# Two graph layers on one core: layer 1's node sums move in among its edge blocks, layer 0's stay behind its last one

### Which function is being tuned?

```python
def _forward(...):                                   # layer 0
    hid = silu(edge_scalars @ fc_w1 * _inv(R))
    w1, w2, w3, w4, w5 = jnp.split(hid @ fc_w2 * _inv(FC_HID), [64, 128, 160, 192], axis=-1)
    es, ev = h_s[edge_src], h_v[edge_src]
    m_s1 = w1 * es * e0
    m_v3 = w5[:, :, None] * jnp.cross(ev, e1[:, None, :]) * _inv(2)
    ...
    agg_s = segment_sum(mid_s, edge_dst) * inv_nn    # agg_v alike
    o_s = agg_s @ lin2_ws * a * _inv(S_MID)          # the node sums
    ...
    return concat([silu(pre_s[:, :64]), (sigmoid(pre_s[:, 64:96])[:, :, None] * pre_v)])
x = _layernorm(x + _L0_gnn_ref(x, node_vec1, src, dst, ...))
x = _layernorm(x + _L1_gnn_ref(x, node_vec1, node_vec1_n2, node_vec1_n3, ..., src, dst, ...))
```

### What does the change do?

Layer 1's node sums of tile t are taken between edge blocks, as soon as no later edge can add to that tile: 23 of 25 tiles inside the loop of edges, which is cut into runs around 23 written-out iterations; the last two follow. If a check of the destinations at run time finds a block too early, the general branch runs instead. Layer 0's list of such iterations is empty: its 25 tiles are summed after its last edge block, all ahead of the gates. Both layers read `acc` directly, with no copy to `stage`; `pre`, `gates`, `base` and the results lie in parts of `acc` that are free by then, `base` no longer goes through HBM, and the norms use `bn_stats`/`bn_aggr`. The final norm is split between ScalarE, GpSimd and VectorE. In the prologue all node columns are loaded at once and kept, the memset of `acc` is in 25 pieces, the stores of the first rows alternate between two buffers, and the tables land by separate semaphores.

```diff
+    loop_nodes = ([], node_at)
...
-        stage = sb("stage", [P, 3, U0 * P])
...
-            looped(pe, n_iter - 1, body, first=2)
-            body(n_iter - 1, last=True)
...
+                with_nodes(pe, n_iter - 1, body, loop_nodes[l])
+                body(n_iter - 1, last=True)
...
+            for t in range(left, n_rows):
+                wait(pe, read, t if t == left else t - 1)
+                node_sums(pe, l, t, bank[6 + t % 2][:, 0:(192, 2 * D)[l]])
...
                     radial(i, 2 * slot)
+                    if node is not None and slot == 0:
+                        pe.wait_ge(e.added, b - 2)
+                        if l == 1:
+                            wait(pe, n2_read, node)
+                        node_sums(pe, l, node, pre_ps if l == 0 else bank[7][:, 0:2 * D])
...
+        def with_nodes(eng, end, body, at):
+            for i in range(2):
+                body(i)
+            a = 2
+            for t, i in enumerate(at):
+                run(eng, a, i, body)
+                body(i, node=t)
+                a = i + 1
+            run(eng, a, end, body)
...
-            pool.memset(acc[:], 0.0).then_inc(acc_zeroed, 1)
-            pool.wait_ge(n0_stored, 16 * n_steps)
+            for t in range(n_rows):
+                pool.memset(tile_of(t, L0), 0.0).then_inc(acc_zeroed, 1)
...
-            with pe.Fori(1, n_steps) as j:
-                pe.wait_ge(n1_in, 32 * j + 32)
-                pe.wait_ge(n1_scaled, j)
-                tile_sums(j, range(NB - 1))
-                turn(j - 1)
-                tile_sums(j, range(NB - 1, NB))
-                linears(j - 1, j + 1)
+            for j in range(n_steps):
+                turn(j)
+                linears(j)
...
-            scale(0)
             gated(0)
-            with dve.Fori(1, n_steps) as j:
-                scale(j)
+            for j in range(1, n_steps):
+                gated(j)
                 collect(j - 1)
```

More of the change, by code:

```diff
@@ L99, in node_steps, with node_iterations @@
     return -(-n_nodes // (NB * P)) | 1
+def node_iterations(n_nodes, n_edges, n_iter, n_rows):
+    at = []
+    for t in range(n_rows // P):
+        edges_before = -(-(t + 1) * P * n_edges // n_nodes) + 2 * ITER
+        i = max(2, 1 + -(-edges_before // ITER), at[-1] + 1 if at else 2)
+        if i > n_iter - 2:
+            break
+        at.append(i)
+    return at
 def gnn_kernel(nc, ins, out, n_nodes, n_edges):
@@ L129, in gnn_kernel @@
         rel = sb("rel", [P, n_pairs, 4])
-        first = sb("first", [1, n_tiles], I32)
+        first = sb("first", [1, n_pairs], I32)
         shift = sb("shift", [P, n_pairs])
@@ L164, in gnn_kernel @@
[L164 to L168, removed]
+        xs = sb("xs", [S, n_steps, NB * P])
+        xv = sb("xv", [96, n_steps, NB * P])
+        x_rows = sb("x_rows", [P, 2, NB, D])
+        z_all = sb("z", [P, 2, NB, D])
+        z = [z_all[:, s] for s in range(2)]
+        h_out = sb("h_out", [P, NB, D])[:]
@@ L169, in gnn_kernel @@
+        flat_prod = prod[:].rearrange("p q h c -> p (q h c)")
+        flat_rows = rows[:].rearrange("p q h c -> p (q h c)")
+        zz = flat_prod[:, 0:NB * 2 * D].rearrange("p (t c) -> p t c", t=NB)
         zz_s = zz[:, :, 0:2 * S].rearrange("p t (m c) -> p t m c", m=2)
         zz_v = zz[:, :, 2 * S:2 * D].rearrange("p t (m c) -> p t m c", m=2)
[L171 to L174, removed]
@@ L175, in gnn_kernel, with tile_of, unit, step_of @@
-        gates = sb("gates", [P, NB, 96])
+        o = NB * 2 * D
+        tv = flat_prod[0:96, o:o + NB * 2 * P].rearrange("p (t m n) -> p t m n", t=NB, m=2)
+        ts = flat_rows[:, 0:NB * P].rearrange("p (t n) -> p t n", t=NB)
+        def tile_of(t, layer):
+            return acc[:, t * layer.units * P:(t + 1) * layer.units * P]
+        def unit(layer, t, u):
+            return tile_of(t, layer).rearrange("p (n u) -> p n u", u=layer.units)[:, :, u]
+        def step_of(j):
+            return acc[:, j * NB * U0 * P:(j + 1) * NB * U0 * P].rearrange("p (t c) -> p t c", t=NB)
@@ L176, in gnn_kernel @@
+        pre = [step_of(j)[:, :, 0:192] for j in range(n_steps)]
+        gates = [step_of(j)[:, :, 192:288] for j in range(n_steps)]
+        base = []
+        for t in range(n_rows):
+            a = max(t * U0 * P + 288, n_pad * U1)
+            while a + D <= (t + 1) * U0 * P:
+                base.append(acc[:, a:a + D])
+                a += D
+        assert len(base) >= n_rows
+        result = [tile_of(t, L1)[:, 0:D] for t in range(n_rows)]
         coef = sb("coef", [P, n_steps, 3, NB])
@@ L275, in looped, with run @@
                     body(i)
+        def run(eng, a, b, body):
+            if b == a + 1:
+                body(a)
+            elif b > a:
+                with eng.Fori(a, b) as i:
+                    body(i)
+        def with_nodes(eng, end, body, at):
+            for i in range(2):
+                body(i)
+            a = 2
[4 more added lines that the diff above has]
+            run(eng, a, end, body)
         def spread(ap, axis, n):
@@ L315, in gnn_kernel @@
         ones = setup[0:1, o + 6:o + 6 + P]
+        o += 6 + P
+        bound = setup[0:1, o:o + n_pairs]
+        o += n_pairs
+        late = setup[0:1, o:o + n_pairs]
+        o += n_pairs
+        late_max = setup[0:1, o:o + 1]
+        flag_far = setup[0:1, o + 1:o + 2]
+        flag_late = setup[0:1, o + 2:o + 3]
+        first_i = flat_rows[0:1, 0:n_tiles].bitcast(I32)
         half = n_tiles // 2
-        assert half <= 512 and n_tiles <= ITER and o + 6 + P <= Q * 2 * L0.pn
+        assert half <= 512 and n_tiles <= ITER and o + 3 <= Q * 2 * L0.pn and n_tiles <= Q * 2 * D
         first_bc = [bank[7][:, 0:half], bank[6][:, 0:half]]
-        tables = [(dst_i, ins["dst"]), (first[0:1, :], ins["first"]), (iota[:], ins["iota"]),
-                  (ident[:], ins["ident"]), (attr[:], ins["attr"]), (coef[:], ins["coef"])]
         c0 = INV_SQRT(64) * INV_SQRT(16)
@@ L345, in step_rows, with row_scale @@
             return dram.rearrange("(j t p) c -> j p t c", t=NB, p=P)
[L347 to L394, removed]
+        def row_scale(table, t, m):
+            return table[:, t // NB, m, t % NB:t % NB + 1]
         class Link:
@@ L594, in every_window, with body @@
                     placed(slot)
-            def body(i, last=False):
+            def body(i, last=False, node=None):
                 begun = not isinstance(i, int) or i > 0
@@ L600, in body @@
                     radial(i, 2 * slot)
+                    if node is not None and slot == 0:
[3 more added lines that the diff above has]
+                        node_sums(pe, l, node, pre_ps if l == 0 else bank[7][:, 0:2 * D])
+                    if node is not None and slot == 1 and l == 0:
+                        pe.wait_ge(n1_scaled, node + 1)
                     if not general and begun:
@@ L613, in edge_tensor @@
             mix(0)
-            looped(pe, n_iter - 1, body, first=2)
-            body(n_iter - 1, last=True)
             if general:
+                looped(pe, n_iter - 1, body, first=2)
+                body(n_iter - 1, last=True)
                 every_window(n_pairs - 1, 1)
-            else:
+                pe.wait_ge(e.added, n_pairs * n_win)
+                left = 0
+            else:
+                with_nodes(pe, n_iter - 1, body, loop_nodes[l])
+                body(n_iter - 1, last=True)
                 block_placed(n_pairs - 2, 0)
@@ L621, in edge_tensor, with node_sums @@
                 block_placed(n_pairs - 1, 1)
+                pe.wait_ge(e.added, n_pairs)
+                left = len(loop_nodes[l])
+            read = (n1_scaled, n2_read)[l]
+            for t in range(left, n_rows):
+                wait(pe, read, t if t == left else t - 1)
+                node_sums(pe, l, t, bank[6 + t % 2][:, 0:(192, 2 * D)[l]])
+        def node_sums(pe, l, t, o):
+            if l == 0:
+                pe.wait_ge(weights_scaled, len(scaled) + len(signed))
+                x = slice(t % NB * P, t % NB * P + P)
+                pe.matmul(o[:, 0:96], xs[:, t // NB, x], self0[0:S, 0:96], start=True, stop=False)
+                pe.matmul(o[:, 96:192], xv[:, t // NB, x], self0[0:96, 96:192], start=False, stop=False,
+                          skip_group_check=True)
+                for u in range(3):
+                    pe.matmul(o[:, 96:192], unit(L0, t, u), r0[:, R0A + 96 * u:R0A + 96 * u + 96], start=False,
+                              stop=False, skip_group_check=True)
+                for u in range(3, 6):
+                    b, n = R0B + 192 * (u - 3), 192 if u < 5 else 96
+                    pe.matmul(o[:, 0:n], unit(L0, t, u), r0[:, b:b + n], start=False, stop=False,
+                              skip_group_check=True)
+                pe.matmul(o[:, 96:192], unit(L0, t, 6), r0[:, R0C:R0C + 96], start=False,
+                          stop=True, skip_group_check=True)
+                pe.matmul(o[:, 0:96], unit(L0, t, 7), r0[:, R0D:R0D + 96], start=False,
```

(227 more changed lines are left out.)

260 lines of the change are left out of this document (81 added, 179 removed).

### Where does the old version spend its time?

One profiled execution on the slowest core, in us unless ns is written; L12 is line 12 of the kernel. 1 busy time (PEld: TensorE's weight loads), 2 busy tenths in 40 slices (PEclk: granted clock), 3 DMA queues, 4 the chain that ended last, 5 costly groups with the idle time before them and its releaser, 6 DMA issues.

```text
span 2414.7 us, 47246 instructions
## 1 busy us (share of the span) xinstructions
PE 2047.8 (85%) x11139; PEld 1228.9 (51%) x11139; DVE 1364.5 (57%) x4273; ACT 512.9 (21%) x1297; POOL 1578.4 (65%) x1635
## 2 busy tenths in 40 slices
PE   5788888888888888788977988888989889898887
PEld 4343433333334334348875555555555555555586
DVE  5666666666666666661444555555555555555534
ACT  0122212112212122112222222222222222222222
POOL 3777777777777777761105777777777777777700
PEclk9888888888888888876777888888788887878888
DMA  3333333333333333330112222222222222222201
GB/s 125 96 92 92 92 92 92 92 93 92 92 92 92 93 92 92 92 90 15 54 41 67 70 71 70 70 70 70 70 70 71 70 70 70 71 70 70 76 22 41
DMA packets 148462, 184.57 MB, mean 76 GB/s; under 512 B 60181, under 2 KB 105653, under 8 KB 148186
## 3 DMA queue, kind: packets, MB, share of 16 engines
q0 software_dynamic: 77568, 132.49, 21.1%
q1 hardware_dynamic: 70282, 51.70, 7.4%
q10 hardware_dynamic: 592, 0.12, 0.0%
HBM read 175.86 MB, written 8.19 MB: 76 GB/s over the span
## 4 chain that ended last, share of the span: by engine, by line
DMA 26%; PE 21%; issue 19%; POOL 16%; DVE 14%; DVEq 2%; SPq 1%; POOLq 0%; ACTq 0%; ACT 0%
DMA rows<-h_rows,idx 23%; POOL rows L472 16%; DVE prod L651 8%; DMA edge_in<-in_edge 3%; PE ps L554 3%; DVE prod L647 2%; PE ps L530 2%; PE ps L964 2%; PE ps L913 2%; PE ps L544 2%; PE ps L909 1%; PE ps L548 1%; PE ps L968 1%; DVEq L660 1%; PE ps L563 1%
## 5 line engine op out<-in xcount | busy, mean ns | idle before, releaser
L472 POOL DMA_INDIRECT rows<-h_rows,idx x1616 | 1530.1, 947 | 612.2 <-issue 387.8
L647 DVE TENSOR_TENSOR prod<-ps,rows 128x256 f32<-128x256 f32 x808 | 339.7, 420 | 506.4 <-DMA rows<-h_rows,idx 285.9
L651 DVE TENSOR_TENSOR prod<-ps,rows 128x288 f32<-128x288 f32 (+1 forms) x1616 | 574.2, 396 | 0.0
L486 ACT ACTIVATE hidden<-ps 128x128 f32<-128x128 f32 (+1 forms) x808 | 244.6, 329 | 1419.4 <-PE ps L530 546.0
L563 PE MATMUL ps<-sel,stage 128*128 128x96 f32 (+2 forms) x2828 | 426.8, 284 | 82.7 <-DVE acc L664 62.0
L563 PEld LDWEIGHTS ps<-sel,stage 128*128 128x128 f32 (+2 forms) x2828 | 375.2, 192 | 211.0 <-DVE acc L664 98.1
L548 PE MATMUL ps<-weights,hidden 128*128 128x192 f32 x1616 | 444.6, 406 | 31.0 <-DVE prod L651 29.2
L554 PE MATMUL ps<-prod,whot 128*32 128x416 f32 (+1 forms) x3232 | 411.7, 588 | 0.8 <-issue 0.8
L548 PEld LDWEIGHTS ps<-weights,hidden 128*128 128x128 f32 x1616 | 306.9, 225 | 185.4 <-ACT hidden L486 73.5
L664 DVE TENSOR_TENSOR acc<-acc,ps 128x256 f32 (+1 forms) x404 | 156.6, 388 | 266.4 <-issue 255.5
L544 PE MATMUL ps<-weights,hidden 64*128 64x224 f32 x1616 | 288.4, 436 | 14.5 <-DVE prod L651 14.0
(11 more groups left out here) (119 smaller groups left out, 1039.2 us busy)
## 6 DMA issues: line engine op xcount, KB each, us to landing
edge_in<-in_edge SPq DMA_DIRECT2D x101, 256.0 KB
rows<-h_rows,idx POOLq DMA_INDIRECT x1616
edge_in<-in_edge SPq DMA_DIRECT2D x202, 20.0 KB
h_rows<-h_out SPq DMA_DIRECT2D x10, 400.0 KB, 2.7
idx<-in_src SPq DMA_DIRECT2D x202, 4.0 KB
x_rows<-in_x_rows SPq DMA_DIRECT2D x5, 400.0 KB
base_rows<-base SPq DMA_DIRECT2D x5, 400.0 KB, 3.5
x_rows<-base_rows SPq DMA_DIRECT2D x5, 400.0 KB, 3.3
```

Of the source, the lines that this page charges most:

```text
L472: pool.indirect_dma_start(out=rows[:, q, h], out_offset=None, in_=h_dram[l], in_offset=bass.IndirectOffsetOnAxis(ap=idx[:, par, 2 * q + h: ...
L486: act.activation(hidden[:, q * wide:(q + 1) * wide], hid_ps[:, q * wide:(q + 1) * wide], ACT.Silu, scale=scale).then_inc(e.hidden, 1)
L647: dve.tensor_tensor(prod[:, q, :, 0:2 * S].rearrange("p h (k c) -> p h k c", k=2), w[:, :, 0:2 * S].rearrange("p h (k c) -> p h k c", k=2) ...
L651: ins_ = dve.tensor_tensor(prod[:, q, h, 2 * S:layer.pn].rearrange("p (k i c) -> p k i c", k=layer.k, i=3), spread(w[:, h, 2 * S:layer.wn] ...
```

### How long did it take before?

| | |
|---|---|
| time, median of 3 runs | 2414.49 us (2414.2 to 2414.85) |
| the profiled execution: its own time | 2416.55 us |
| its span | 2414.7 us |
| granted TensorE clock, mean | 0.835 |
| busy TensorE / weight load | 2047.8 us (85%) / 1228.9 us (51%) |
| busy GpSimd | 1578.4 us (65%), 1530.1 of them in 1616 gathers |
| busy VectorE / ScalarE | 1364.5 us (57%) / 512.9 us (21%) |
| DMA | 184.57 MB, 76 GB/s on average |

### What was predicted before the run?

GpSimd's gathers, 10.0 us per iteration, were taken to pace layer 1's edges, with TensorE having about 1.1 us spare. 2414 - 93 + 20 + 25 - 15 = 2351 us, between 2312 and 2400.

### What happened to the run time?

New time over old: 0.9607, so faster.

The changed kernel takes 2320.7 us (2319.0 to 2322.6, 4 runs) against 2414.67 us before: ratio 0.9607, 95% interval 0.959 to 0.9624, 94 us less. Its profiled execution has a span of 2320.7 us.

The account below looks back on a forecast made before the run.

Parts of the forecast that it names:

- Tail: Behind the last add: two tiles, their rows, square root, scaling and stores left, about 22 us; -93 us.
- Edges of layer 1: Layer 1's edge loop: 83 us of TensorE sums come in, in lumps that can hold up a gather; +20 us charged.
- Between the layers: Node stretch: layer 0's sums all come first, then gating, turning and linear parts, 230 us against 199; +25 us after savings.
- the five steps of turning and linear parts: Node stretch, after layer 0's sums: no longer overlapping with them, 5 x 16 us.
- Prologue: Before layer 0's edges: VectorE's first scaling gets through sooner, two node steps no longer wait for setup; -15 us.
- in 25 pieces it gets through sooner: Prologue: VectorE's first scaling, 17.6 us behind one long GpSimd memset, waits less once that is cut; part of -15 us.
- The strongest way to the other side: Edge loop and node stretch: no TensorE slack, +83 us; 46 loop entries and exits, +46; node stretch +30; 2465 us; slower 0.05.

### Why was the prediction right, and where its terms were off?

The main cause of the 94 us: while the edges of layer 1 run, GpSimd issues one gather per 1.25 us, 808 of them in 1010 us, and these gathers set how long the stretch lasts. The 23 node sums that used to follow the last edge now run in TensorE's spare time, so they cost 1.4 to 1.7 us there and not the 82 us of TensorE time that they cost behind the edges. With these sums and their norm put back behind the last edge the kernel takes 2410.1 us against 2320.7, and the stretch behind the last gather grows from 23 to 114 us. With half of layer 1's gathers left out, so that TensorE sets the pace, the same placement costs 109 us in the loop and saves 91 behind it. The forecast of 2351 us had this mechanism and the direction right, and came 30 us too high. Three of its four terms were too high, by 46 us together, and the fourth, the prologue, was 15 us too low. That these partly cancel is luck.

- Tail: forecast -93 us, from 3.6 us a tile and about 22 us left behind the last add. Measured 16.2 us left there, where there were 115.1; counted from the last gather it is 23.3 us against 122.9, or -99.6 us. The place of the sums is 91 us of it: 82 us for the 23 sums, the rest for the scaling of their tiles, which now runs beside the last two sums. Reading `acc` directly and the shorter norm are the other 8.5.
- Edges of layer 1: forecast +20 us, because TensorE was taken to have 1.1 us per iteration to spare and the sums come in lumps of 3.6 us. Measured +1.4 us. The spare time was read from a busy share of 89% at a mean clock of 0.83. That share was itself a product of the lowered clock. With half of layer 1's gathers left out and the sums behind the loop TensorE does an iteration in 7.3 us at clock 1.00, so 2.7 us of 10 were spare. The lumps don't reach GpSimd at all, whose longest wait is 0.4 us; only when each sum is computed twice, in lumps of about 7 us, does it wait up to 2.0 us and the gathers' stretch grow by 9.8 us.
- Between the layers: forecast +25 us, measured +4.4 us. The 25 sums took 128 us in a row (1086.4 to 1214.7 us), 5.1 us each, where 5.5 and 137 were forecast; the first gating took the 10 us forecast. The term that was mis-sized is the five steps of turning and linear parts, at 16 us each, for which the forecast named no row. They took 11.4 us each (1225.0 to 1282.1 us), 23 us less in all. A step is 45 records of TensorE: 15 transposes of one record and 15 products of two.
- Prologue: forecast -15 us, measured 0. This term's mechanism was wrong, and the step that failed is "in 25 pieces it gets through sooner", said of VectorE beside GpSimd's memset. VectorE's cast began at 2.2 us and ended at 24.5 us, after the last of 25 memsets that GpSimd ran without a gap from 1.9 to 24.1 us. Cutting the memset left no opening, and TensorE's first product came at 24.6 us, 1.8 us later than before; the other changes of the prologue only made that good. With the memsets done by ScalarE the cast took 0.57 us, the first gather came at 44.3 us instead of 64.9, and the kernel took 2302.8 us. The Trainium skill, page "SBUF — State Buffer", section "Who interferes with whom", says that GpSimd has only the port pair that it shares with VectorE, and that a VectorE copy, cast or `tensor_scalar` in a two-port mode blocks fully while GpSimd holds it; the cast's 22.3 us beside the memsets and 0.57 us without them agree.
- The strongest way to the other side was that TensorE had no slack and each loop entry cost 1 us, 2465 us in all. GpSimd's steady 1.25 us per gather rules it out where GpSimd paces: the stretch grew by 1.4 us in all, and no run shows 1 us per entry. Part of it is real where TensorE is the limit, with half of the gathers left out: there the loop grew by 109 us, of which 86 us are the sums and 23 us short waits of TensorE for VectorE, about 1 us per tile. Whether these come from VectorE's work on the tile's rows or from the split loop was not tested.

### What carries over to other kernels?

Find the engine whose instructions follow one another without a wait, here GpSimd with one gather per 1.25 us. Work moved beside it is free as long as the others keep its pace, and costs its full price or more once they don't (109 us here, for 82 to 86 us of sums). The same move for layer 0, which this kernel leaves out, was worth another 111 us.

Don't read slack from the busy share of an engine whose clock is lowered: take its time per iteration at full clock, here 7.3 us against 8.9 us shown. Look also whether the clock does rise when work is added; below is a stretch in which it did not.

Zeroing by GpSimd beside VectorE's setup held VectorE up. Moved to ScalarE it did not and saved 18 us, while cutting it into pieces that follow one another saved nothing.

### What was not expected of the hardware?

More work made TensorE's clock faster. Among the edges of layer 1 the granted clock was 0.83 with no sums, 0.89 with them, 0.96 with each computed twice, and 1.00 with them once and half of the gathers left out. The Trainium skill, page "TensorE: Matmul & The Clock Gate", Part 1, says that the throttled state is the default and activity releases it; these four runs agree.

One stretch does not fit that. In the changed kernel's stretch of layer 0's sums TensorE is busy 20.00 of 20 us and the mean clock is 0.67, and 0.66 over all 128 us. Behind the edges of layer 1, with the sums all put there, it is also busy 20.00 of 20 us and the clock is 1.00. The 0.67 is a mean of the two levels, 1.2 and 2.4 GHz, between which the clock goes back and forth there: it is 0.50 (the lower level) from 1106 to 1110 us and 1.00 from 1114 to 1118, and a tile took 4.6 us at one time and 5.4 at another. The two kinds of sums differ in their records, 20 a tile of several shapes against 16 a tile; no run tells why the clock is low in the one and not in the other.

A row of 25 back-to-back memsets of GpSimd held a VectorE instruction that was ready at 2.2 us until all of them were over, not only until the one in progress had ended.
